# Cross-attention on one core: key and value projections from split operands, one context load per batch, values a batch behind the keys

**Trace summary.** One profiled execution on the slowest core, in us unless ns is written; L12 is line 12 of the kernel. 1 busy time (PEld: TensorE's weight loads), 2 busy tenths in 40 slices (PEclk: granted clock), 3 DMA queues, 4 the chain that ended last, 5 costly groups with the idle time before them and its releaser, 6 DMA issues. The chain is left out here.

```text
span 1162.5 us, 28063 instructions
## 1 busy us (share of the span) xinstructions
PE 957.1 (82%) x9176; PEld 759.3 (65%) x9176; DVE 857.2 (74%) x1699; ACT 577.1 (50%) x1172; POOL 546.3 (47%) x599
## 2 busy tenths in 40 slices
PE   3677788787724899999999999999994798999996
PEld 2577777777612466666666666666662587887886
DVE  3689999999643677777777877777763867777775
ACT  1455565565211376666666766667673123322222
POOL 4667766766354444444444444444201533333333
PEclk9799999999855799999999999999996799999999
DMA  4100110100015877677777676777601100000001
GB/s 123 32 25 17 32 32 16 32 24 8 16 43 146 218 173 169 159 177 179 168 171 182 163 176 161 162 179 172 160 5 51 44 5 21 21 20 19 18 19 32
DMA packets 88740, 103.69 MB, mean 89 GB/s; under 512 B 33586, under 2 KB 81780, under 8 KB 85492
## 3 DMA queue, kind: packets, MB, share of 16 engines
q1 hardware_dynamic: 88676, 102.87, 35.7%
HBM read 74.81 MB, written 27.87 MB: 88 GB/s over the span
## 5 line engine op out<-in xcount | busy, mean ns | idle before, releaser
L876 DVE TENSOR_REDUCE nm<-bank 112x1 bf16<-112x375 f32 x512 | 260.8, 545 | 50.8 <-PE bank L794 43.8
L920 ACT ACTIVATE PT<-bank 128x448 f32<-128x448 f32 x384 | 207.3, 543 | 154.6 <-PE bank L806 153.6
L794 PE MATMUL bank<-KS,QS 126*112 126x375 bf16 x512 | 156.1, 339 | 8.4 <-ACT mT L945 4.8
L806 PEld LDWEIGHTS bank<-QS,KS 127*128 127x128 bf16 x1536 | 109.8, 98 | 58.1 <-ACT PT L920 12.5
L806 PE MATMUL bank<-QS,KS 127*128 127x112 bf16 x1536 | 139.2, 213 | 8.4 <-DMA QS<-mT 4.9
L1296 POOL TENSOR_TENSOR hT<-h,hT 128x448 fp32r<-128x448 f32 x64 | 81.7, 1308 | 128.8 <-DVE hT L123 128.8
L1002 POOL TENSOR_TENSOR xres<-x,b_rows 112x256 f32 (+1 forms) x32 | 23.2, 725 | 203.7 <-DVE x L901 203.7
L1261 ACT ACTIVATE h<-bank,b 128x448 f32<-128x448 f32 x64 | 40.6, 635 | 124.2 <-PE bank L1136 120.1
L130 PE MATMUL bank<-w,hT 128*112 128x256 f32 x768 | 99.4, 285 | 1.1 <-POOL hT L1296 1.0
L130 PEld LDWEIGHTS bank<-w,hT 128*112 128x112 f32 x768 | 94.7, 178 | 8.4 <-issue 6.0
L773 PE MATMUL bank<-PT,V 128*17 128x112 f32 x3072 | 98.5, 261 | 0.2 <-ACT aT L925 0.2
(11 more groups left out here) (161 smaller groups left out, 2041.6 us busy)
## 6 DMA issues: line engine op xcount, KB each, us to landing
k_parts<-kp SPq DMA_DIRECT2D x32, 562.5 KB, 5.0
KS<-k_parts SPq DMA_DIRECT2D x32, 562.5 KB, 5.2
KS<-k_parts SPq DMA_DIRECT2D x32, 375.0 KB, 5.9
ctxK<-in_ctxT SPq DMA_DIRECT2D x32, 187.5 KB, 2.6
KS<-k_parts SPq DMA_DIRECT2D x32, 187.5 KB, 6.0
ctxV<-in_ctxT SPq DMA_DIRECT2D x32, 187.5 KB, 4.4
q_parts<-qp SPq DMA_DIRECT2D x16, 336.0 KB, 5.3
QS<-q_parts SPq DMA_DIRECT2D x32, 168.0 KB, 5.6
```

The costliest lines, as they stand in the source:

```text
L794: pe.matmul(mx_bank[h % MX][0:S, 0:SC], QS[kk][jj][0:SHIFT_ROW, h, :], KS[kk][jj][0:SHIFT_ROW, h, :], start=True, stop=True).then_inc(s["m ...
L806: mm = pe.matmul(st_bank[slot % 2][:, i * S:(i + 1) * S], KS[k][j][:, u * 4 + i, CHUNK[c]:CHUNK[c] + 128], QS[k][j][:, u * 4 + i, :], star ...
L876: dve.tensor_reduce(nm[:, h:h + 1], mx_bank[h % MX][0:S, 0:SC], AX.X, ALU.max, negate=True).then_inc(s["max_done"], 1)
L920: act.activation(PT[(j * SLOTS + slot) % RING][:, :], st_bank[slot % 2][:, 0:W], ACT.Exp).then_inc(s["pt_done"], 1)
```

**Old kernel.**

| | us |
|---|---|
| median of 3 runs | 1166.01 |
| lowest, highest | 1163.58, 1167.11 |
| profiled execution, time | 1164.41 |
| its span | 1162.5 |

**Task.**

```python
# x (32,112,256); ctx_512 (32,375,128); HEADS, D_K = 16, 16
x = layernorm(x + gla(x, ...))
qh = (x @ Wq + bq)            # split into 16 heads
kh = (ctx_512 @ Wk + bk)
vh = (ctx_512 @ Wv + bv)
scores = einsum('bhqd,bhkd->bhqk', qh, kh) / sqrt(D_K)
attn = softmax(scores)
out = einsum('bhqk,bhkd->bhqd', attn, vh)
x = layernorm(x + concat(out) @ Wo + bo)
x = layernorm(x + ffn(x, ...))
```

**Patch.**

- `Wk`, `Wv` and each batch's context are split into a high F32R part and the rest; a projection piece of keys or values is three single-pass matmuls (`product`: high x high, low x high, high x low) in place of one F32 matmul. VectorE takes the high part of the context (slot 1), GpSimd the rest.
- The context is loaded once per batch (`ctxr`, 375 columns and a zero one) and kept split in `ctxp` for two batches; values are projected for batch b + 3 and keys for b + 4, in other slots, and queries at slot 3 into the bank `misc`.
- GpSimd splits the keys one batch later (b + 3), and now also makes the second BF16 part of keys and queries, which VectorE made.
- Row maxima go in 11 groups, five of which hold two heads in two neighbouring banks and are reduced by one instruction.
- SyncE's order in a step is now: tokens, store of the key parts, context load, store of the query parts, `shift_row`, stacked loads. Before: context for values, stacked loads, tokens, context for keys, `shift_row`, store of the key parts, store of the query parts.
- 40 semaphore increments of TensorE at the start of the phase (`LEAD`) are left out.

```diff
--- before.py
+++ after.py
...
@@ -580,8 +580,10 @@
     bq = sb("bq", [128, KE])
     bqs = sb("bqs", [128, KE])
     idb = sb("idb", [128, 128], BF16)
-    ctxK = sb("ctxK", [C, SC])
-    ctxV = sb("ctxV", [C, SC])
+    wkp = [sb(f"wkp{i}", [C, E], F32R) for i in range(2)]
+    wvp = [sb(f"wvp{i}", [C, E], F32R) for i in range(2)]
+    ctxr = sb("ctxr", [C, SCE])
+    ctxp = [[sb(f"ctxp{j}{i}", [C, SCE], F32R) for i in range(2)] for j in range(2)]
     kf = sb("kf", [128, KE, SC])
     kr = sb("kr", [128, KE, SC])
...
@@ -592,7 +594,9 @@
     QS = [[sb(f"QS{k}{j}", [SHIFT_ROW + 1, NH, S], BF16) for j in range(2)] for k in range(2)]
     V = [sb(f"V{k}", [128, 2, CHUNKS, NH, VW]) for k in range(2)]
     RING = 6
-    MAXIMA = {9: (2, 0, 2), 10: (2, 2, 2), 11: (2, 4, 2), 0: (1, 6, 2), 1: (1, 8, 1), 2: (1, 9, 2), 3: (1, 11, 1), 4: (1, 12, 2), 5: (1, 14, 1), 6: (1, 15, 1)}
+    HEADS = [(0, 2), (2, 1), (3, 2), (5, 1), (6, 2), (8, 1), (9, 2), (11, 1), (12, 2), (14, 1), (15, 1)]
+    GROUPS_OF = len(HEADS)
+    MAXIMA = {9: (2, (0,)), 10: (2, (1, 2)), 11: (2, (3,)), 0: (1, (4,)), 1: (1, (5,)), 2: (1, (6,)), 3: (1, (7,)), 4: (1, (8,)), 5: (1, (9, 10))}
     PT = [sb(f"PT{k}", [128, W]) for k in range(RING)]
     nm = sb("nm", [S, NH], BF16)
...
     stack_in = [sem(f"stack_in{j}") for j in range(2)]
     st_bank, mx_bank, pv_bank, pj, misc = m.bank[0:2], m.bank[2:5], m.bank[5], m.bank[6], m.bank[7]
-    MX = len(mx_bank)
+    mx_pair = m.psum[0:S, 2 * 512:4 * 512].rearrange("p (a n) -> p a n", a=2)[:, :, 0:SC]
     N = PAIRS
     NW = 7 * 16
 
     def pieces(p, j):
 
         b = p * 2 + j
...
+            sp.wait_ge(s["ctx_clear"], 1)
+            sp.dma_start(ctxr[:, 0:SC], io["ctxT"][:, 0:SC]).then_inc(s["ctx_in"], 16)
             for dst, src in ((wk[:, :], io["Wk"]), (wv[:, :], io["Wv"]), (wq[:, :, :], io["Wq"].rearrange("(k p) n -> p k n", p=128)),
                              (wo[:, :, :], io["Wo_units"]), (vmask[:, :], io["c_vmask"]),
...
@@ -698,33 +707,28 @@
 
                 for j in range(2):
                     b = p * 2 + j
-                    if there(b + 2, B):
-
-                        after(sp, s["v_ps"], (b + 2) * CHUNKS)
+                    keep_tokens(b - 2, j)
+                    if there(b + 3, B):
+
+                        sp.wait_ge(s["k3"], (b + 4) * KE)
                         apart(sp, m)
-                        sp.dma_start(ctxV[:, :], io["ctxT"][:, bass.ds((b + 2) * SC, SC)]).then_inc(s["ctxV_in"], 16)
+                        sp.dma_start(kscr[bass.ds(b + 3, 1)].rearrange("a c t p n -> p (a c t) n"), kp[:, :, :, :].rearrange("p c t n -> p (c t) n")).then_inc(s["kscr_in"], 16)
+                    if there(b + 5, B):
+
+                        sp.wait_ge(s["ctx_low"], b + 5)
+                        apart(sp, m)
+                        sp.dma_start(ctxr[:, 0:SC], io["ctxT"][:, bass.ds((b + 5) * SC, SC)]).then_inc(s["ctx_in"], 16)
+                    if j == 0 and there(p + 2, N):
+
+                        sp.wait_ge(s["q3"], p + 3)
+                        apart(sp, m)
+                        sp.dma_start(qscr[bass.ds((p + 2) * 2, 2)].rearrange("b c t p n -> p (b c t) n"), qp[:, :, :, :, :].rearrange("p b c t n -> p (b c t) n")).then_inc(s["qscr_in"], 16)
+                    shift_row(b + 1, 1 - j, k if j == 0 else nk)
                     if there(b + 3, B):
 
                         after(sp, s["st_ps"], b * SLOTS)
                         apart(sp, m)
                         load_stack(b + 3, p + 1 + j, 1 - j, nk if j == 0 else k)
-                    keep_tokens(b - 2, j)
-                    if there(b + 5, B):
-
-                        sp.wait_ge(s["k_ps"], (b + 5) * KE)
-                        apart(sp, m)
-                        sp.dma_start(ctxK[:, :], io["ctxT"][:, bass.ds((b + 5) * SC, SC)]).then_inc(s["ctxK_in"], 16)
-                    shift_row(b + 1, 1 - j, k if j == 0 else nk)
-                    if there(b + 4, B):
-
-                        sp.wait_ge(s["k3"], (b + 5) * KE)
-                        apart(sp, m)
-                        sp.dma_start(kscr[bass.ds(b + 4, 1)].rearrange("a c t p n -> p (a c t) n"), kp[:, :, :, :].rearrange("p c t n -> p (c t) n")).then_inc(s["kscr_in"], 16)
-                    if j == 0 and there(p + 2, N):
-
-                        sp.wait_ge(s["q3"], p + 3)
-                        apart(sp, m)
-                        sp.dma_start(qscr[bass.ds((p + 2) * 2, 2)].rearrange("b c t p n -> p (b c t) n"), qp[:, :, :, :, :].rearrange("p b c t n -> p (b c t) n")).then_inc(s["qscr_in"], 16)
             steps(sp, -2, 2, N - 4, N + 2, step)
...
@@ -733,25 +737,26 @@
         def _(pe):
             pe.wait_ge(s["w_here"], NW)
             pe.wait_ge(s["ready"], 1)
-            for _ in range(LEAD):
-                apart(pe, m)
-
-            def project(kind, q, i, prior):
+            pe.wait_ge(s["w_low"], 2)
+
+            def project(kind, q, i, jq, prior):
                 after(pe, *prior)
                 if kind == "k":
-                    pe.wait_ge(s["ctxK_in"], (q + 1) * 16)
-                    pe.matmul(pj[:, 0:SC], wk[:, i * 128:(i + 1) * 128], ctxK[:, :], start=True, stop=True).then_inc(s["k_ps"], 1)
+                    pe.wait_ge(s["ctx_low"], q + 1)
+                    product(pe, pj[:, 0:SCE], [w[:, i * 128:(i + 1) * 128] for w in wkp], [c[:, :] for c in ctxp[jq]], True, True).then_inc(s["k_ps"], 1)
                 elif kind == "q":
                     for e in range(KE):
-                        mm = pe.matmul(pj[:, 0:GT], wq[:, e, i * 128:(i + 1) * 128], m.x1T[:, e, bass.ds(q * GT, GT)], start=(e == 0), stop=(e == KE - 1))
+                        mm = pe.matmul(misc[:, 0:GT], wq[:, e, i * 128:(i + 1) * 128], m.x1T[:, e, bass.ds(q * GT, GT)], start=(e == 0), stop=(e == KE - 1))
                     mm.then_inc(s["q_ps"], 1)
                 else:
-                    pe.wait_ge(s["ctxV_in"], (q + 1) * 16)
-                    pe.matmul(pj[:, 0:E], ctxV[:, CHUNK[i]:CHUNK[i] + 128], wv[:, :], start=True, stop=True).then_inc(s["v_ps"], 1)
+                    pe.wait_ge(s["ctx_low"], q + 1)
+                    product(pe, pj[:, 0:E], [c[:, CHUNK[i]:CHUNK[i] + 128] for c in ctxp[jq]], [w[:, :] for w in wvp], True, True).then_inc(s["v_ps"], 1)
 
             def prior(p, j, slot):
 
-                work = pieces(p, j)
+                work = {x: y for x, y in pieces(p, j).items() if y[0] != "q"}
+                if pieces(p, j)[slot][0] == "q":
+                    return s["q_sb"], 0
                 before = [x for x in work if x < slot]
                 if before:
...
-                                h = first + i
-                                if h == 0:
+                            if i < len(groups) and there(a, B):
+                                g = groups[i]
+                                if g == 0:
                                     pe.wait_ge(stack_in[jj], (p + 2) * LOADS * 16)
-                                after(pe, s["max_done"], a * NH + h + 1 - MX)
-                                if h == 0:
                                     after(pe, s["mT_sb"], a)
-                                pe.matmul(mx_bank[h % MX][0:S, 0:SC], QS[kk][jj][0:SHIFT_ROW, h, :], KS[kk][jj][0:SHIFT_ROW, h, :], start=True, stop=True).then_inc(s["max_ps"], 1)
+                                after(pe, s["max_done"], a * GROUPS_OF + g - 1)
+                                first, n = HEADS[g]
+                                for h in range(first, first + n):
+                                    mm = pe.matmul(mx_bank[bank_of(g, h - first)][0:S, 0:SC], QS[kk][jj][0:SHIFT_ROW, h, :], KS[kk][jj][0:SHIFT_ROW, h, :], start=True, stop=True)
+                                mm.then_inc(s["max_ps"], 1)
 
                         if there(b, B):
...
 
-                            pe.wait_ge(s["max_done"], (b + 1) * NH + NH)
+                            pe.wait_ge(s["max_done"], (b + 2) * GROUPS_OF)
                             pe.transpose(mx_bank[0][0:NH, 0:S // 2].bitcast(BF16), nm[:, :], idb[0:S, 0:S]).then_inc(s["mT_ps"], 1)
                         row_scores(1)
...
-                            project(*work[slot], prior(p, j, slot))
+                            kind, q, i = work[slot]
+                            if kind == "q":
+                                after(pe, s["x2T_sb"], b - 1)
+                                after(pe, s["q_sb"], q * 2 + i)
+                            project(kind, q, i, 1 - j if kind == "v" else j, prior(p, j, slot))
                         if there(b - 2, B) and slot == 0:
 
...
@@ -838,9 +852,15 @@
 
         @block.vector
         def _(dve):
+            dve.memset(ctxr[:, SC:SCE], 0.0).then_inc(s["ctx_clear"], 1)
             dve.memset(ones[:, :], 1.0).then_inc(s["ones_done"], 1)
             dve.wait_ge(s["w_here"], NW)
             dve.tensor_scalar(bqs[:, :], bq[:, :], DK ** -0.5, None, ALU.mult).then_inc(s["ready"], 1)
+            for w, parts in ((wk, wkp), (wv, wvp)):
```

(104 more changed lines are left out.)

**Effect.** Change in run time: +6.9%.

The changed kernel takes 1246.1 us (median of 4 runs, 1245.38 to 1247.86) against 1166.56 us: ratio 1.0686, 95% interval [1.0665, 1.0706]. It is 79.5 us slower; the prediction was 1161 us with a range of 1138 to 1180.

The account below looks back on a forecast made before the run. TensorE (95% busy) was taken to bound the steady stretch, with even batches held by the row behind GpSimd's chain. Steady part -4 us, last four batches -4, fill +5: net about -3, so 1161 us, range 1138 to 1180.

Parts of the forecast that it names:

- The mechanism: Even batches: the row of maxima waits behind the stores on SyncE's queue, so a batch takes 0.8 us more than before.
- the landing: Row of maxima in even batches: issued at about 14 us behind a key store, it lands at about 16.2.
- The slower end that the prediction named: Row queues for both stores in even batches, the key store in odd: 16 us each, kernel 1182; any slowdown over 0.3%: 0.38.
- Odd batches: GpSimd's chain is some 3 us shorter there, so TensorE's 14.3 us bounds the batch, 1.1 us less than before.
- The expected gain: TensorE's own batch: cheaper key and value pieces and queries leaving the shared bank save about 1.1 us, to 14.3.
- The 0.53 us wait: First value piece waiting for the queries' eviction; with queries out of the shared bank, about 0.5 us saved per batch.
- The fill: Start of the phase, where GpSimd's chain is longer: costs about +5 us.
- The longer GpSimd chain: Even batches: context rest, casts and subtractions take about 11.4 us from about 2 us in; query parts done at 13.4.
- The last four batches gain 4 us: End of the phase: the last four batches, with no splits left, give -4 us.

**Why the prediction was wrong.**

**The main cause of the measured outcome: a 3.5 KB row that TensorE needs before each batch was put behind two large stores in the program of SyncE's one queue.** It waited first for GpSimd to finish the parts that the stores carry, then for the stores' traffic, and kept TensorE waiting for up to 5.2 us in every second batch (an even batch, in which the query parts of a pair are stored too). Issued on a queue of its own (ScalarE's), with nothing else undone, the kernel took 1181.2 us instead of 1246.1; issued first on the same queue, 1182.7. Moving only that row behind the stores in the kernel before made it 1216.2 instead of 1164.4.

- *The mechanism was foreseen, its size was not.* The prediction said that in even batches the row would go out 14 us into the batch and land 2.2 us later, so that the batch takes 16.2 us. In one such batch it went out 14.8 us in and took 4.5 us, and even batches took 19.0. So the issue time was nearly right, and the failed term is the landing: a row that landed in 1.7 us when issued ahead of the stores takes a median of 3.6 us over even and odd batches, and up to 4.8, when issued behind them. The slower end that the prediction named, 16 us for every batch and 1182 us, was this same queueing, also sized too small: the mean batch took 18.0.
- *Odd batches were called free of it, at 14.3 us; they took 17.0.* In the batch measured, TensorE's granted clock fell from 1.00 to 0.50 with the wait of 3.9 us, and the next batch began at half the clock: 5.05 us for work that took 3.41 one batch earlier. The clock fell like this with each of the 12 such waits (3.6 to 5.2 us) between 456 and 859 us. "TensorE: Matmul & The Clock Gate" of the Trainium skill (HAM oscillation) describes this: a matmul stream that is interrupted by a transfer falls back to the slow clock and pays again on restart; the trace agrees, at 0.50 after 3.94 us without work. The prediction counted the wait once and left this second price out. With the row on its own queue the clock stayed at 1.00 from 500 to 820 us, and odd batches took 15.2. With only the row moved back in the kernel before, the waits were shorter (2.5 us at most from 500 to 660 us), the clock was 0.97 there, and odd batches took 15.9.
- *The expected gain was hardly there.* TensorE's own batch was to fall by 1.1 us to 14.3; where the row did not disturb it, it fell by 0.3, to 15.2. Three passes were estimated at 0.5 us for keys and 0.36 for values; from start to next start they take a mean of 0.63 and 0.47 (500 to 820 us, row on its own queue). The F32 pieces of the kernel before take 0.73 and 0.49 by the same measure; the prediction had read 0.44 for values, which only some of them reach (0.43 to 0.54). Per batch that is 2 x 0.10 and 3 x 0.02 saved, about 0.26 us instead of 0.65, close to the 0.3 by which the undisturbed batch fell. The 0.53 us wait of a value piece for the queries' eviction was only exchanged for a 0.61 us wait of the third value piece for the second one's eviction, since both use one bank. With the row on ScalarE's queue and single F32 matmuls in place of the three passes, the splits kept, the kernel took 1185.2 us against 1181.2, inside each other's intervals: the three passes are worth 4 us as measured, and may be worth nothing. An undisturbed batch differs by 0.2 us (15.4 against 15.2).
- *The fill, the start of the phase, was put at +5 us and cost 10.3,* of which 3.2 remain with the row on its own queue.
- *The longer GpSimd chain* (the casts and subtractions that split keys and queries) was rightly seen as part of the path, since it holds the row back, and was sized well: it was to end 13.4 us into an even batch and ended 13.7 us into the one measured. With its casts to the second parts given back to VectorE the kernel took 1225.4 us. But it matters through the row. With the row freed GpSimd still does the same work, and the kernel takes 1181.2.
- *"The last four batches gain 4 us"* also failed: the end of the phase after the 24 steady batches is 7.5 us longer than before, and 6.6 us longer with the row on its own queue.

The strongest rival to this account was that GpSimd's chain itself bounds a batch, through stores and stacked loads. It would have left the kernel at 1210 us or more once the row was freed; it fell to 1181.2.

What stays open: with the row on its own queue the kernel is still 17 us slower than before (1.4% by the medians, interval 1.2 to 1.9). Its trace puts 3 us at the start of the phase, 6 in 24 batches, where the row is still late in many even ones, and 6.6 at the end. With the row first on SyncE's queue TensorE hardly waited for it (3.7 us in all), and yet the kernel took 1182.7 us, so not all of this remainder is the row's; VectorE then waited up to 1.3 us a batch for the context. No run took the end of the phase apart, and none put back the 40 increments that were left out at its start.

**What to carry to other kernels.**

On a queue that issues in program order, each transfer inherits every wait that stands before it; place the small transfer that the busiest engine needs next ahead of large ones that are only needed later, and check its slack (here 1.0 us) before moving anything in front of it. A wait of TensorE can cost twice, by its length and by the half clock after it: in the batch measured, 3.9 us of waiting and 1.6 to 1.9 us of slower work. And take the price of several single-pass matmuls from start-to-start times of the same dtype in the trace before counting a saving from fewer passes.

**What the runs showed of the hardware.**

A queue of its own did not shield a small transfer. On ScalarE's queue the row of 3.5 KB took a median of 3.5 us to land and up to 5.5; in one batch it was issued within 0.01 us of a 562.5 KB store. Ahead of the store on the shared queue, it took 1.7 us. What its own queue gave it was an early issue, 0.3 us after its copy, where behind the stores it had been 2.9 us. "DMA: Bandwidth & Descriptors" of the Trainium skill (Queues, rings and completion order) says that the queues of SyncE and ScalarE run on the same 16 DMA engines, and that a completion increment lands only after every earlier write of its engine, across its queues. A row that lands late from either queue fits both, but no run here tells them apart.

A subtraction on GpSimd took different times with other work on VectorE beside it, from 500 to 660 us. The one of the keys (`kr`, 128x375) took 902 ns against 1077 before, and 1011 with the casts back on VectorE. The one of the queries (`qr`, 128x448) went the other way: 1469 ns against 1088 before, and 1732 with the casts back. So the time of a GpSimd instruction was no constant to be carried from one kernel to the next; which instruction of VectorE slowed which was not tested. In an even batch the two nearly cancel: 2 x 0.18 us less for the keys, 0.38 more for the queries.
